# Output row normalisation on GpSimd in place of VectorE, in a graph attention layer

**Trace summary.** How to read it: one execution, slowest core, us unless ns; L and a number is a source line. 1 busy time by engine, 2 the same in 40 slices (tenths; PEclk the granted TensorE clock), 3 DMA queues, 4 the chain that set the end, 5 groups by cost and what they waited for, 6 DMA issues and landing times.

```text
span 1985.8 us, 37792 instructions
## 1 busy us (share of the span) xinstructions
PE 1849.9 (93%) x12736; PEld 1715.1 (86%) x12736; DVE 1567.7 (79%) x3435; ACT 1439.3 (72%) x2657; POOL 376.5 (19%) x442
## 2 busy tenths in 40 slices
PE   5697999999999999999999999999999999998865
PEld 4596999989898999989899998989999898987754
DVE  5264887979788897888889797888979788887855
ACT  1475777878787787878777787877777787776733
POOL 0111121122222112221211212121121212221100
PEclk8898999999999999999999999999999999988989
DMA  5262516153452615344251525435162543515201
GB/s 175 83 201 102 187 62 212 60 187 123 149 173 72 209 57 202 103 161 160 91 195 62 205 91 170 151 107 193 63 209 75 180 139 122 188 55 203 65 21 32
DMA packets 123331, 263.04 MB, mean 132 GB/s; under 512 B 13826, under 2 KB 30978, under 8 KB 123140
## 3 DMA queue, kind: packets, MB, share of 16 engines
q1 hardware_dynamic: 94468, 159.17, 23.8%
q0 software_dynamic: 28672, 101.47, 15.0%
HBM read 142.35 MB, written 118.23 MB: 131 GB/s over the span
## 4 chain that ended last, share of the span: by engine, by line
PE 55%; ACT 23%; issue 9%; DVE 8%; DMA 3%; POOL 1%; SPq 1%; ACTq 0%; POOLq 0%; DVEq 0%
PE pair L472 13%; PE pair L315 7%; PE pair L362 6%; PE pair L364 5%; PE pair L435 5%; PE pair L297 4%; PE pair L299 4%; PE pair L298 4%; PE pair L459 3%; ACT signs L1029 3%; ACT share L1067 2%; ACT eb L1132 2%; ACT share L1070 2%; ACT eb L1134 2%; DVE xb L596 2%
## 5 line engine op out<-in xcount | busy, mean ns | idle before, releaser
L472 PE MATMUL pair<-h,pt 128*128 128x256 f32 x2048 | 470.5, 383 | 0.0
L472 PEld LDWEIGHTS pair<-h,pt 128*128 128x128 f32 x2048 | 382.8, 192 | 50.3
L297 PE MATMUL pair<-wfh,o1h 128*128 128x258 f32 x1024 | 309.7, 302 | 8.9 <-DVE o1f L605 8.3
L298 PE MATMUL pair<-wfl,o1h 128*128 128x258 f32 x1024 | 290.6, 284 | 0.0
L299 PE MATMUL pair<-wfh,o1l 128*128 128x258 f32 x1024 | 290.0, 283 | 0.0
L315 PE MATMUL pair<-xf,w1f 128*128 128x256 f32 x1024 | 251.1, 390 | 15.6 <-DMA xf<-in_xT 12.9
L1284 POOL DMA_INDIRECT got<-sums,idx x128 | 148.1, 1157 | 513.1 <-DMA sums<-share 289.3
L315 PEld LDWEIGHTS pair<-xf,w1f 128*128 128x128 f32 x1024 | 188.9, 194 | 38.1 <-issue 16.3
L297 PEld LDWEIGHTS pair<-wfh,o1h 128*128 128x128 f32 x1024 | 194.1, 190 | 12.7 <-issue 9.8
L1115 ACT ACTIVATE xm<-xm,mn 128x1024 f32<-128x1024 f32 x128 | 146.7, 1146 | 72.8 <-DVE mn L753 72.8
L298 PEld LDWEIGHTS pair<-wfl,o1h 128*128 128x128 f32 x1024 | 195.1, 191 | 1.6
(11 more groups left out here) (132 smaller groups left out, 4641.8 us busy)
## 6 DMA issues: line engine op xcount, KB each, us to landing
sums<-share SPq DMA_DIRECT2D x256, 258.0 KB, 2.2
rows<-sorted_rows SPq DMA_DIRECT2D x128, 258.0 KB, 3.9
xf<-in_xT SPq DMA_DIRECT2D x64, 256.0 KB, 3.5
vb<-in_x SPq DMA_DIRECT2D x64, 256.0 KB, 3.1
out<-vb SPq DMA_DIRECT2D x64, 256.0 KB, 2.4
sorted_rows<-rows,idx POOLq DMA_INDIRECT x128, 2.8
got<-sums,idx POOLq DMA_INDIRECT x128, 5.1
got<-in_adj SPq DMA_DIRECT2D x3, 512.0 KB, 10.9
```

The lines of the kernel that those rows point to most:

```text
L297: nc.tensor.matmul(dst, ah_, bh_, start=start, stop=False)
L298: nc.tensor.matmul(dst, ah_, bl_, start=False, stop=False)
L472: mm = nc.tensor.matmul(bank[7][:, 0:O], pt[:, s, (c % 4) * P:(c % 4 + 1) * P], h2[:, c, 0:O], start=c == 0, stop=c == NT - 1)
```

**Starting point.**

| | before |
|---|---|
| median of 3 runs | 1984.71 us (1984.6 to 1990.63) |
| profiled execution, own time | 1987.56 us |
| profiled execution, span | 1985.8 us |
| TensorE (PE) busy | 1849.9 us, 93% |
| VectorE (DVE) busy | 1567.7 us, 79% |
| ScalarE (ACT) busy | 1439.3 us, 72% |
| GpSimd (POOL) busy | 376.5 us, 19% |

**Reference program.**

```python
def _gat(inp, adj_mask, W, a):
    h = jnp.matmul(inp, W)
    F_ = h.shape[-1]
    f1 = jnp.matmul(h, a[:F_, 0])
    f2 = jnp.matmul(h, a[F_:, 0])
    e = jax.nn.leaky_relu(f1[:, :, None] + f2[:, None, :], ALPHA)
    if adj_mask is not None:
        e = jnp.where(adj_mask[None, :, :] > 0, e, NEG_INF)
    att = jax.nn.softmax(e, axis=2)
    return jax.nn.elu(jnp.einsum('bij,bjf->bif', att, h))

# x is (16, 1024, 256), mlp1_w (256, 512), W_fc (512, 512), mlp2_w (512, 256), W_hand (256, 256)
out = jax.nn.relu(jnp.matmul(x, mlp1_w) + mlp1_b)
residual = out
out = _gat(jax.nn.relu(out), None, W_fc, a_fc)
out = jax.nn.elu(out) + residual
out = jax.nn.relu(jnp.matmul(out, mlp2_w) + mlp2_b)
residual = out
out = _gat(jax.nn.relu(out), adj, W_hand, a_hand)
out = jax.nn.relu(jax.nn.elu(out) + residual)
return _layernorm(x + out, axis=-1)       # (v - mean) / sqrt(var + 1e-5) on rows of 256
```

**Patch.** The function `norm_out` moves from the VectorE program to the GpSimd program, with the same two operations on 128x256 a chunk, and the engine name in them changes. On GpSimd it is placed behind `rstd` of its chunk: directly behind for chunks 0 and 2, behind the eight scatters for chunk 1, and in the next pass, between two gathers, for chunk 3. In addition the written orders in `body` of SyncE, TensorE, VectorE and ScalarE are new ones; the operations in them are the same except for `norm_out`. The work and its bounds in waits are otherwise unchanged.

```diff
 # VectorE
-            def norm_out(b, c):
-                if b not in live:
-                    return
-                w.wait_ge(S["rstd_done"], NQ * b + c + 1)
-                for i in range(2):
-                    v = vb[:, c % 2, i, :]
-                    dve.tensor_scalar(v, v, bmv[:, c % 2, i, 0:1], rsd[:, c % 2, i:i + 1], ALU.subtract, ALU.mult)\
-                        .then_inc(S["o_done"], 1)
...
-                norm_out(i + 1, 0)
...
-                norm_out(i + 1, 1)
...
-                norm_out(i + 1, 2)
...
-                norm_out(i + 1, 3)
...
+                logits(i + 2, 0)
+                starts(i + 3)
 # GpSimd
+            def norm_out(b, c):
+                if b not in live:
+                    return
+                w.wait_ge(S["rstd_done"], NQ * b + c + 1)
+                for i in range(2):
+                    v = vb[:, c % 2, i, :]
+                    pool.tensor_scalar(v, v, bmv[:, c % 2, i, 0:1], rsd[:, c % 2, i:i + 1], ALU.subtract, ALU.mult)\
+                        .then_inc(S["o_done"], 1)
...
                 gather(i + 2, 6)
+                norm_out(i, 3)
                 gather(i + 2, 7)
                 rstd(i + 1, 0)
+                norm_out(i + 1, 0)
                 all_max(i + 3)
                 rstd(i + 1, 1)
                 scatter(i + 3, 0)
...
                 scatter(i + 3, 7)
+                norm_out(i + 1, 1)
                 rstd(i + 1, 2)
+                norm_out(i + 1, 2)
                 rstd(i + 1, 3)
 # SyncE
-                store_out(i, 3)
+                store_u(i + 2, 7)
                 store_v(i + 2, 6)
                 store_v(i + 2, 7)
-                store_u(i + 2, 7)
+                store_out(i, 2)
                 load_x(i + 3, 3)
                 load_res(i + 1, 0)
                 load_x(i + 4, 0)
+                store_out(i, 3)
...
 # TensorE, one stretch of many
-                mlp2(i + 2, 3)
                 p_transpose(i + 1, 7, 0)
                 agg(i + 1, 6)
                 p_transpose(i + 1, 7, 1)
-                mlp1(i + 4, 1, 1)
+                mlp2(i + 2, 3)
                 agg(i + 1, 7)
...
```

More of the change, by code:

```diff
@@ L255, in body @@
                 load_sorted(i + 3, 3)
-                store_u(i + 3, 0)
                 load_sorted(i + 3, 4)
                 store_v(i + 3, 0)
+                store_u(i + 3, 0)
+                store_u(i + 3, 1)
                 store_v(i + 3, 1)
-                store_out(i + 1, 2)
-                store_u(i + 3, 1)
+                store_u(i + 3, 2)
                 store_v(i + 3, 2)
-                store_u(i + 3, 2)
+                store_u(i + 3, 3)
                 store_v(i + 3, 3)
-                store_u(i + 3, 3)
+                store_v(i + 3, 4)
                 store_u(i + 3, 4)
-                store_v(i + 3, 4)
                 store_u(i + 3, 5)
@@ L476, in body @@
             def body(i):
-                sums_u(i + 2, 7)
-                proj1(i + 3, 1, 0)
-                proj1(i + 3, 1, 1)
                 mlp1(i + 3, 2, 0)
+                mlp1(i + 3, 2, 1)
                 p_transpose(i + 1, 0, 0)
-                mlp1(i + 3, 2, 1)
+                proj1(i + 3, 2, 0)
                 p_transpose(i + 1, 0, 1)
-                proj1(i + 3, 2, 0)
+                proj1(i + 3, 2, 1)
                 p_transpose(i + 1, 1, 0)
-                proj1(i + 3, 2, 1)
                 proj1(i + 3, 3, 0)
                 p_transpose(i + 1, 1, 1)
-                agg(i + 1, 0)
                 proj1(i + 3, 3, 1)
                 mlp1(i + 3, 3, 0)
+                agg(i + 1, 0)
+                g_transpose(i + 2, 0)
                 p_transpose(i + 1, 2, 0)
-                g_transpose(i + 2, 0)
                 mlp1(i + 3, 3, 1)
                 proj1(i + 3, 4, 0)
+                g_transpose(i + 2, 1)
                 p_transpose(i + 1, 2, 1)
-                g_transpose(i + 2, 1)
                 agg(i + 1, 1)
                 proj1(i + 3, 4, 1)
-                proj1(i + 3, 5, 0)
                 g_transpose(i + 2, 2)
                 p_transpose(i + 1, 3, 0)
+                proj1(i + 3, 5, 0)
+                p_transpose(i + 1, 3, 1)
                 proj1(i + 3, 5, 1)
-                p_transpose(i + 1, 3, 1)
                 g_transpose(i + 2, 3)
+                agg(i + 1, 2)
+                proj1(i + 3, 6, 0)
+                p_transpose(i + 1, 4, 0)
                 mlp2(i + 2, 0)
-                proj1(i + 3, 6, 0)
-                agg(i + 1, 2)
-                p_transpose(i + 1, 4, 0)
                 g_transpose(i + 2, 4)
@@ L513, in body @@
                 p_transpose(i + 1, 4, 1)
+                agg(i + 1, 3)
                 proj1(i + 3, 7, 0)
-                agg(i + 1, 3)
                 g_transpose(i + 2, 6)
@@ L521, in body @@
                 mlp2(i + 2, 2)
-                p_transpose(i + 1, 5, 0)
                 agg(i + 1, 4)
                 below(i + 3, 0)
-                p_transpose(i + 1, 5, 1)
+                p_transpose(i + 1, 5, 0)
                 below(i + 3, 1)
@@ L531, in body @@
                 below(i + 3, 4)
+                p_transpose(i + 1, 5, 1)
+                below(i + 3, 5)
+                mlp1(i + 4, 1, 0)
+                below(i + 3, 6)
+                below(i + 3, 7)
                 p_transpose(i + 1, 6, 0)
-                below(i + 3, 5)
-                below(i + 3, 6)
+                agg(i + 1, 5)
                 p_transpose(i + 1, 6, 1)
-                below(i + 3, 7)
-                mlp1(i + 4, 1, 0)
-                agg(i + 1, 5)
-                mlp2(i + 2, 3)
+                mlp1(i + 4, 1, 1)
                 p_transpose(i + 1, 7, 0)
@@ L546, in body @@
                 proj2(i + 2, 0)
+                proj1(i + 4, 0, 1)
+                sums_v(i + 3, 0)
                 sums_u(i + 3, 0)
-                sums_v(i + 3, 0)
                 proj2(i + 2, 1)
+                rest_v(i + 3, 0)
                 rest_u(i + 3, 0)
-                rest_v(i + 3, 0)
+                sums_v(i + 3, 1)
                 sums_u(i + 3, 1)
-                sums_v(i + 3, 1)
                 proj2(i + 2, 2)
+                rest_v(i + 3, 1)
                 rest_u(i + 3, 1)
-                rest_v(i + 3, 1)
+                proj2(i + 2, 3)
                 sums_u(i + 3, 2)
                 sums_v(i + 3, 2)
-                proj2(i + 2, 3)
+                proj2(i + 2, 4)
                 rest_u(i + 3, 2)
@@ L563, in body @@
                 sums_v(i + 3, 3)
-                proj2(i + 2, 4)
+                proj2(i + 2, 5)
                 rest_u(i + 3, 3)
-                proj2(i + 2, 5)
                 rest_v(i + 3, 3)
@@ L571, in body @@
                 rest_u(i + 3, 4)
+                sums_u(i + 3, 5)
+                proj2(i + 2, 7)
                 rest_v(i + 3, 4)
-                sums_u(i + 3, 5)
+                rest_u(i + 3, 5)
                 sums_v(i + 3, 5)
-                proj2(i + 2, 7)
-                rest_u(i + 3, 5)
+                sums_u(i + 3, 6)
+                g2_spread(i + 2)
                 rest_v(i + 3, 5)
-                sums_u(i + 3, 6)
                 sums_v(i + 3, 6)
-                proj1(i + 4, 0, 1)
-                g2_spread(i + 2)
+                rest_u(i + 3, 6)
+                sums_u(i + 3, 7)
                 rest_v(i + 3, 6)
-                rest_u(i + 3, 6)
+                proj1(i + 4, 1, 0)
                 sums_v(i + 3, 7)
+                proj1(i + 4, 1, 1)
             w.wait_ge(S["ld_w0"], 16)
@@ L793, in norm_in @@
                 dve.bn_aggr(bmv[:, c % 2, i, :], bst[:, i, :]).then_inc(S["mean"], 1)
-            def norm_out(b, c):
-                if b not in live:
-                    return
-                w.wait_ge(S["rstd_done"], NQ * b + c + 1)
-                for i in range(2):
-                    v = vb[:, c % 2, i, :]
-                    dve.tensor_scalar(v, v, bmv[:, c % 2, i, 0:1], rsd[:, c % 2, i:i + 1], ALU.subtract, ALU.mult)\
-                        .then_inc(S["o_done"], 1)
             def body(i):
-                logits(i + 1, 0)
                 logits(i + 1, 1)
+                o1_evac(i + 3, 2)
                 heads(i + 1, 0)
                 p_copy(i + 1, 0)
-                o1_evac(i + 3, 2)
                 logits(i + 1, 2)
                 gather_sum(i + 2, 0)
-                heads(i + 1, 1)
[L813 to L819, removed]
+                o1_low(i + 3, 2)
+                gather_sum(i + 2, 1)
+                p_copy(i + 1, 1)
+                logits(i + 1, 3)
+                elu1(i + 2, 0)
+                gather_sum(i + 2, 2)
+                heads(i + 1, 1)
+                g_sum(i + 2, 0)
                 elu1(i + 2, 1)
                 gather_sum(i + 2, 3)
-                norm_in(i + 1, 0)
-                g_sum(i + 2, 0)
+                elu2(i + 1, 0)
                 o1_evac(i + 3, 3)
@@ L826, in body @@
                 g_sum(i + 2, 1)
-                elu1(i + 2, 3)
                 p_copy(i + 1, 2)
                 gather_sum(i + 2, 4)
```

(133 more changed lines are left out.)

**Forecast.** The prediction took TensorE to bound the kernel where the change acts. Its terms, 6 + 3 - 2, made about 7 us less, 1978 us, with a range of 1962 to 1995 us.

**Effect.** Change in run time: +2.1%.

| | before | after |
|---|---|---|
| median | 1984.65 us (4 runs) | 2027.12 us (2024.32 to 2031.64, 4 runs) |
| ratio, 95% interval | | 1.0209 (1.0182 to 1.0236): slower |
| profiled execution, span | 1985.8 us | 2022.6 us |
| TensorE (PE) busy | 1849.9 us | 1871.1 us |
| VectorE (DVE) busy | 1567.7 us | 1537.2 us |

The change made the kernel 2.1% slower. VectorE did lose work, and GpSimd had room for it; neither explains the time. The rows that answer to those of before follow.

The account below looks back on a forecast made before the run.

Parts of the forecast that it names:

- What bounds the kernel: From 180 to 1800 us TensorE is busy 1585 of 1620 us, leaving only 35 us open.
- VectorE's 52 us lie off the path: 128 operations of 0.408 us leave VectorE, 3.3 us a graph; nearly all of it off the path.
- What move and new order recover in the middle: TensorE's waits for VectorE and ScalarE, 17 us over 1620 us; a third recovered, about 6 us.
- The drain: In TensorE's last 66 us, half of the last graph's 3.3 us and some exchange of order give 3 us back.
- GpSimd's operation at 0.8 to 1.6 us: Estimate for one 128x256 operation, twice to four times VectorE's 0.408; the two ending the kernel add 0.8 to 2.4 us.
- The way to the other side: SyncE's chunk 1 store delays sorted-row loads 1 to 1.5 us in 16 graphs: about 2004 us; slower by over 0.3%: 0.22.
- The sum that gave a gain of 7 us: Whole kernel: 6 from the middle plus 3 from the drain minus 2 for GpSimd's last operations, giving 1978 us.
- The chances: For the whole kernel: faster by over 0.3% 0.48, within 0.3% 0.30, slower by over 0.3% 0.22.

**Why the prediction was wrong.**

The main cause of the measured 2.1% is the place of one call. The normalisation of chunk 1 stands on GpSimd behind the eight scatters, and the store that waits for it stands on SyncE ahead of the loads of the sorted rows. With that one call moved ahead of the scatters and nothing else changed, the kernel took 1969.45 us instead of 2027.12. With the call left behind the scatters and the loads of sorted rows moved ahead of that store on SyncE, it took 1982.18 us where it took 2029.18 without this move (both with the addition of x to one row tile later in VectorE's order).

- **What bounds the kernel: right.** I said that TensorE bounds it in the steady state, with 35 us open between 180 and 1800 us. The loss came through TensorE: 33.8 us of waits and 21.9 us of longer busy time, against the kernel with the call ahead of the scatters.
- **VectorE's 52 us lie off the path: right as far as it goes.** With the old orders and the normalisation on GpSimd ahead of the scatters, VectorE was relieved by 31 us and the kernel took 1991.93 us, where the kernel before took 1986.85 beside it.
- **What move and new order recover in the middle: too small.** I put it at a third of 17 us, 6 us. With chunk 1 ahead of the scatters TensorE is busy 1600.5 of the 1620 us, where it was 1585.0, so they recover 15.5 us. Neither recovers anything alone: the ratio to the kernel before is 1.0017 with the new orders and the normalisation left on VectorE, 1.0023 with the normalisation moved in the old orders, and 0.9902 with both and the call ahead of the scatters.
- **The drain: right in its net to within 2 us.** I put 3 us back and 2 us lost for GpSimd's operations at the very end. From the last scatter's end to the end of the span it takes 198.1 us with the call ahead of the scatters and took 197.6 us before; the part of it from the last 1/sqrt on grew from 5.9 to 8.5 us. So 2.6 us were lost and about 2 came back.
- **GpSimd's operation at 0.8 to 1.6 us: right.** It took 1.224 us.
- **The way to the other side: the step that failed.** The sum that gave a gain of 7 us has no term for it. I named the right place as a rival, the store of chunk 1 ahead of the loads of rows, and gave it 1 to 1.5 us a graph in sixteen graphs and a low chance. The traces show about 3.4 us in fourteen graphs. I named only the store's wait for GpSimd (1.24 + 1.22 us) and left out that the load of x behind the store waits until the store has landed (2.22 us) and also stands ahead of the loads of rows. Both were to be read: the load of x waits for the store of the same buffer in the code, and stores of this size were on the page before with 2.4 us to landing.
- **The price of an idle TensorE: left out.** I took a late start as its own length. At or shortly behind nine of the fourteen new waits, 2.4 us long on average, the granted clock fell to half, 0.50 to 0.55 for 3.6 us in the graph read, and TensorE's busy time over the run was 21.9 us more than with the call ahead of the scatters, beside 33.8 us of waits. Of these 21.9 us 15.6 are the half clock. The Trainium skill, "TensorE: Matmul & The Clock Gate", section "What's actually happening", has just these two levels of the clock; the rows agree.
- **The chances.** I gave a slower kernel 0.22, and read TensorE's 35 open us as the bound of what the change could do there. But they bound only the gain: with TensorE 98% busy little is there to hide a late start, and of 3.4 us a graph 2.4 us came back as its wait.

From the spans: before 1985.8, less 18.5 for move and orders with the call ahead of the scatters, plus 55.3 for the place of the call, is 2022.6 us.

**What to carry to other kernels.**

Before an operation goes to another engine, follow its result to the queue that picks it up and list everything that stands behind that pickup in written order, with the landing time of each transfer that something in the list waits for. In this kernel two operations of 1.22 us on an engine that was 19% busy delayed eight loads by about 3.4 us a graph, because they stood behind that engine's urgent work and ahead of somebody else's, with a landing in between. When the bounding engine has little slack, allow for a lower clock after a wait as well as for the wait: here that was 21.9 us of longer busy time beside 33.8 us of waits.

**What the runs showed of the hardware that I had not expected.**

With the normalisation on GpSimd, some VectorE instructions take longer. The largest case is L699, which adds two gathered halves; its rows in the tile view of `got`, of the new orders with the normalisation on VectorE and then of after:

```profile
L699 DVE SCALAR_TENSOR_TENSOR got<-got,bc x128: 744/750/758, 128.6 to 1865.3; 128x516 f32<-128x516 f32 x128
```

```profile
L699 DVE SCALAR_TENSOR_TENSOR got<-got,bc x128: 745/750/1141, 128.8 to 1895.8; 128x516 f32<-128x516 f32 x128
```

The median stays and the maximum grows by 0.38 us; by line the mean goes from 750 to 792 ns. The addition of x (L789) grows from a mean of 420 to 462 ns. Together that is 128 x (42 + 42) ns, about 11 us of VectorE. The Trainium skill, "SBUF — State Buffer", section "SBUF: two separate sides", says that a VectorE instruction with two SBUF inputs and a GpSimd instruction that reads SBUF lock each other out of a shared port; both lines have two SBUF inputs, and the rows agree: in after, the 15 of the 128 instructions of L699 that overlap a normalisation on GpSimd in time take 1.11 us on average and the other 113 take 0.75, and for L789 it is 0.81 us for 14 and 0.42 for 114. No run here isolates the port. It cost no time that can be seen: the kernel with chunk 1 ahead of the scatters, at 1969.45 us, has the same lengthened instructions (792 and 463 ns).
